# Decoder layer on eight cores: first rotation in two PSUM banks, alternate key and query blocks, output tiles over six steps

### Which function is being tuned?

```python
def _L0_attn_ref(x, Wq, bq, Wk, bk, Wv, bv, W0, b0):
    q = rope(x @ Wq + bq)          # pairs of columns turned by a cos and a sin table
    k = rope(x @ Wk + bk)
    v = x @ Wv + bv
    qh, kh, vh = heads(q), heads(k), heads(v)
    attn = softmax(qh @ kh.T / sqrt(32))
    return merge(attn @ vh) @ W0 + b0
...
x = layernorm(x + _L0_attn_ref(x, ...))
x = layernorm(x + _L0_xattn_ref(x, ctx, ...))
x = layernorm(x + _L0_ffn_ref(x, ...))
```

### Which lines change?

The units alternate key and query blocks (k0, q0, k1, q1, ...) in place of pairs. POOL keeps the product with cos, into a second buffer, while DVE makes the shuffle, the product with sin and the sum in one of two PSUM banks (O_ACC, S_ACC). The low parts of the weight blocks k1 to k3 and q1 to q3 and of the value weights move from DVE to POOL. Loads go in order of use without a wait for x; the first keys and queries are stacked while later units are made. The first 12 value products go from ahead of the lead into it. The rows of ones come by DMA rather than from a POOL memset, and 5 warm-up matmuls more run at the start and 4 within unit 0. In both attentions, products of the output tiles 0 to 3 with groups 0 and 1 are spread over steps 10 to 15 by a table.

```diff
--- before.py
+++ after.py
...
-WARM_UP = 8
+WARM_UP = 13
...
+
+
+FILL = {10: ((0, 0),), 11: ((1, 0),), 12: ((2, 0), (3, 0)), 13: ((0, 1),), 14: ((1, 1), (2, 1)), 15: ((3, 1),)}
...
         def unit_place(layer, i):
-            return ("kkqqkkqq"[i], i % 2 + 2 * (i // KT)) if layer == SELF else ("kq"[i // KT], i % KT)
+            return ("kq"[i % 2], i // 2) if layer == SELF else ("kq"[i // KT], i % KT)
         def k_raw(i):
-            return (raw if i < 2 else prob[:, 0])[:, i].rearrange("p (k m) -> p k m", k=KT)
+            return (raw if i < 2 else prob[:, 2])[:, i].rearrange("p (k m) -> p k m", k=KT)
         def out_tile(layer, t):
@@ -261,8 +265,11 @@
             if layer == CROSS:
                 return parts_of(layer, i)[1].bitcast(F32), None
-            buf = values if i % 4 < 2 else prob[:, 2]
-            return buf[:, 2 * (i % 2)], buf[:, 2 * (i % 2) + 1]
+            return values[:, i % 2], values[:, 2 + i % 2]
+
+        def rotor(i):
+
+            return (O_ACC, S_ACC)[i % 2]
...
-                    sp.wait_ge(k_lo_done, 2)
+                    sp.wait_ge(block_lo["k"][0], 1)
+                    sp.wait_ge(block_lo["k"][1], 1)
...
@@ -334,39 +344,40 @@
                 else:
                     sp.dma_start(q_raw[:, i], d["a_wq"][:, :, cols]).then_inc(q_raw_in[i], 16)
+            sp.dma_start(x_raw[:, 0], d["xT"][0]).then_inc(x_in[0], 16)
             load_block("k", 0)
-            for k in range(KT):
+            for k in range(1, KT):
                 sp.dma_start(x_raw[:, k], d["xT"][k]).then_inc(x_in[k], 16)
-            load_block("k", 1)
-            sp.dma_start(tables[0], d["rotary"][0]).then_inc(table_in[0], 16)
             sp.dma_start(b_qk[:, 1], d["a_bk"]).then_inc(small_in, 16)
             sp.dma_start(b_qk[:, 0], d["a_bq"]).then_inc(small_in, 16)
-            sp.dma_start(b_v[:, :], d["a_bv"]).then_inc(small_in, 16)
-            load_block("q", 0)
-            load_block("q", 1)
-
-            sp.wait_ge(x_lo_done, KT)
-            load_block("k", 2)
-            load_block("k", 3)
-            sp.dma_start(tables[1], d["rotary"][1]).then_inc(table_in[1], 16)
-            load_block("q", 2)
-            load_block("q", 3)
-            for t in range(2, KT):
+            for t in range(KT):
+                if t:
+                    load_block("k", t)
+                load_block("q", t)
                 sp.dma_start(tables[t], d["rotary"][t]).then_inc(table_in[t], 16)
             load_raw("v0", d["a_wv"])
-            sp.dma_start(o_raw[:, :], d["a_bo"]).then_inc(bo_in, 16)
...
+
+            stack_first_keys(SELF, 0, range(2))
+            stack_queries(SELF, 0, range(2))
+            stack_first_keys(SELF, 0, (2,))
+            stack_queries(SELF, 0, (2,))
+            sp.wait_ge(const_ready, 8)
+            sp.dma_start(k_stack[96:98, :, :].bitcast(F32),
+                         inv_sum[0:2, :].unsqueeze(1).broadcast_to([2, H, S])).then_inc(ones_rows, 16)
+
+            sp.wait_ge(cos_done, UNITS // 2)
+            sp.wait_ge(sin_done, UNITS // 2)
+            sp.dma_start(acc[:, :, :], d["a_wo"]).then_inc(o_raw_in, 16)
+            stack_queries(SELF, 0, range(FIRST, NC))
+            sp.dma_start(b_v[:, :], d["a_bv"]).then_inc(b_v_in, 16)
             stack_keys(SELF, range(FIRST, NC))
-            stack_queries(SELF, 0, range(FIRST, NC))
-
-            sp.wait_ge(cos_done, UNITS)
-            sp.wait_ge(sin_done, UNITS)
-            sp.dma_start(acc[:, :, :], d["a_wo"]).then_inc(o_raw_in, 16)
             stack_first_keys(SELF, 1)
             max_rows(SELF, 0)
             stack_queries(SELF, 1, range(1))
+
+            sp.wait_ge(cos_done, UNITS)
+            sp.wait_ge(sin_done, UNITS)
+            sp.dma_start(o_raw[:, :], d["a_bo"]).then_inc(bo_in, 16)
...
-            pool.wait_ge(const_ready, 7)
-            pool.memset(k_stack[96:128, :, :].bitcast(F32), 1.0).then_inc(ones_rows, 1)
-            pool.wait_ge(ones_rows, 1)
+            pool.memset(inv_sum[0:2, :], 1.0).then_inc(const_ready, 1)
...
-            def rotate(i):
+            def times_cos(i):
+
                 t = unit_place(SELF, i)[1]
                 pool.wait_ge(table_in[t], 16)
-                pool.wait_ge(swapped, i + 1)
-                w, w2 = work_of(SELF, i)
-                pool.tensor_tensor(w, w, tables[t][:, 0], ALU.mult).then_inc(cos_done, 1)
-                pool.tensor_tensor(w2, w2, tables[t][:, 1], ALU.mult).then_inc(sin_done, 1)
...
+                pool.wait_ge(g_evac, GI["unit", SELF, i] + 1)
+                if i >= 2:
+
+                    pool.wait_ge(turned_unit, i - 1)
+                w, w_cos = work_of(SELF, i)
+                pool.tensor_tensor(w_cos, w, tables[t][:, 0], ALU.mult).then_inc(cos_done, 1)
+
+            def block_low(which, i):
+
+                pool.wait_ge(block_hi[which][i], 1)
+                hi, lo = w_hi[SLOT[which + "0"]], w_lo[SLOT[which + "0"]]
+                src = k_raw(i) if which == "k" else q_raw[:, i]
+                cols = slice(P * i, P * i + P)
+                pool.tensor_tensor(lo[:, :, cols], src, hi[:, :, cols], ALU.subtract).then_inc(block_lo[which][i], 1)
...
-            for i in range(UNITS):
-                rotate(i)
-            for i in range(DVE_UNITS, UNITS):
-                low_unit(SELF, i)
+            times_cos(0)
+            block_low("k", 1)
+            times_cos(1)
+            block_low("q", 1)
+            block_low("k", 2)
+            times_cos(2)
+            block_low("q", 2)
+            times_cos(3)
+            block_low("k", 3)
+            times_cos(4)
+            block_low("q", 3)
+            times_cos(5)
+            split_low("v0", 0, 1)
+            times_cos(6)
+            split_low("v0", 1, 3)
+            times_cos(7)
+            split_low("v0", 3, KT)
...
-                if layer == SELF and i >= 4:
-
-                    act.wait_ge(unit_split, i - 3)
+                if layer == SELF and i >= 2:
+
+                    act.wait_ge(swapped, i - 1)
+                    act.wait_ge(cos_done, i - 1)
...
                 if i == 0:
                     act.wait_ge(x_lo_done, KT)
-                act.activation(parts_of(SELF, i)[0], work_of(SELF, i)[0], ACT.Identity).then_inc(part_hi_done, 1)
+                act.activation(parts_of(SELF, i)[0], rotor(i)[:, :], ACT.Identity).then_inc(part_hi_done, 1)
...
+            x_high(0)
+            block_high("k", 0)
+            for k in range(1, KT):
+                x_high(k)
+            block_high("q", 0)
+            act.wait_ge(small_in, 32)
+            unit(SELF, 0)
+            block_high("k", 1)
+            unit(SELF, 1)
+            round_unit(0)
+            block_high("q", 1)
+            block_high("k", 2)
+            unit(SELF, 2)
+            round_unit(1)
+            block_high("q", 2)
+            unit(SELF, 3)
+            round_unit(2)
+            block_high("k", 3)
+            unit(SELF, 4)
+            round_unit(3)
+            block_high("q", 3)
+            unit(SELF, 5)
+            round_unit(4)
+            split_tile("v0", 0)
+            unit(SELF, 6)
+            round_unit(5)
+            for k in range(1, KT):
+                split_tile("v0", k)
+            unit(SELF, 7)
+            round_unit(6)
+            round_unit(7)
             value(SELF, 0)
-            round_unit(UNITS - 1)
             value(SELF, 1)
-            value(SELF, 2)
             act.wait_ge(o_raw_in, 16)
             for k in range(KT):
                 act.activation(w_hi[SLOT["o0"]][:, k], acc[:, k], ACT.Identity).then_inc(o0_hi, 1)
+            value(SELF, 2)
...
                 dve.wait_ge(g_evac, GI["unit", SELF, i] + 1)
                 link(dve.tensor_copy(pause[:, 1:2], pause[:, 0:1]))
-                w, w2 = work_of(SELF, i)
-                dve.stream_shuffle(w2, w, [r ^ 1 for r in range(32)]).then_inc(swapped, 1)
+                dve.stream_shuffle(rotor(i)[:, :], work_of(SELF, i)[0], [r ^ 1 for r in range(32)]).then_inc(swapped, 1)
+
+            def times_sin(i):
+
+                t = unit_place(SELF, i)[1]
+                dve.wait_ge(table_in[t], 16)
+                dve.wait_ge(swapped, i + 1)
+                dve.tensor_tensor(rotor(i)[:, :], rotor(i)[:, :], tables[t][:, 1], ALU.mult).then_inc(sin_done, 1)
             def rotated(i):
-                w, w2 = work_of(SELF, i)
+
                 dve.wait_ge(cos_done, i + 1)
                 dve.wait_ge(sin_done, i + 1)
-                dve.tensor_tensor(w, w, w2, ALU.add).then_inc(turned_unit, 1)
+                dve.tensor_tensor(rotor(i)[:, :], rotor(i)[:, :], work_of(SELF, i)[1], ALU.add).then_inc(turned_unit, 1)
             def low_unit(i):
+
+                which, mt = unit_place(SELF, i)
                 dve.wait_ge(part_hi_done, i + 1)
+                if which == "k":
+
+                    dve.wait_ge(block_lo["q"][mt], 1)
                 hi, lo = parts_of(SELF, i)
```

(164 more changed lines are left out.)

### Where does the old version spend its time?

The page is one execution under the profiler, slowest core; times in us unless marked ns, Lnnn a source line. Parts: engine busy times, 40 slices in busy tenths (PEclk is TensorE's granted clock), DMA queues, the critical chain, the costliest instruction groups (busy, mean ns, idle before and its releaser), DMA issues.

```text
span 284.1 us, 3505 instructions; the slowest of 8 cores (276.1 to 284.1 us)
## 1 busy us (share of the span) xinstructions
PE 245.7 (86%) x1162; PEld 148.8 (52%) x1162; DVE 207.1 (73%) x259; ACT 145.4 (51%) x269; POOL 153.8 (54%) x158
## 2 busy tenths in 40 slices
PE   5997945996956999989999897999999997997891
PEld 4675823873422443534488775864444453545641
DVE  1488999886599399798569614895779898355862
ACT  3444441306451566687348632347676664824553
POOL 8266676606790159938008601802995992706622
PEclk9996895898695999999999999999999999999997
DMA  5988644999920000400610897957000000000003
GB/s 130 280 242 270 141 95 101 191 234 232 276 72 2 0 2 2 150 0 2 250 46 0 193 256 178 212 129 177 11 0 6 1 2 2 0 0 1 2 1 148
DMA packets 15330, 28.69 MB, mean 101 GB/s; under 512 B 4464, under 2 KB 8816, under 8 KB 14416
## 3 DMA queue, kind: packets, MB, share of 16 engines
q1 hardware_dynamic: 15312, 28.47, 38.2%
HBM read 14.70 MB, written 1.05 MB: 55 GB/s over the span
## 4 chain that ended last, share of the span: by engine, by line
PE 40%; DVE 18%; POOL 16%; issue 10%; DMA 8%; SPq 4%; ACT 3%; POOLq 0%; DVEq 0%
PE g L1141 6%; POOL acc L480 6%; PE x L1158 6%; PE g L1265 5%; PE x L1234 5%; PE o_acc L1181 5%; PE g L1126 5%; POOL acc L473 5%; PE s_acc L1197 4%; DMA prob<-a_wq 3%; DVE res L1028 3%; DVE w_lo L813 2%; DMA prob<-xT 2%; DVE values L827 2%; SPq L310 2%
## 5 line engine op out<-in xcount | busy, mean ns | idle before, releaser
L847 DVE TENSOR_REDUCE neg_max<-x 128x2 f32<-128x1024 f32 x64 | 75.7, 1214 | 25.0 <-PE x L1158 24.8
L652 ACT ACTIVATE prob<-g 128x512 f32<-128x512 f32 x128 | 69.6, 597 | 46.4 <-PE g L1265 45.3
L473 POOL TENSOR_TENSOR acc<-prob 128x512 f32<-128x512 f32 x32 | 42.1, 1346 | 39.5 <-PE s_acc L1197 23.2
L1265 PE MATMUL g<-q_stack,k_stack 98*128 98x512 f32 x128 | 47.9, 448 | 2.7 <-DMA q_stack<-neg_rows 2.2
L1158 PE MATMUL x<-k_stack,q_stack 96*128 96x512 f32 x128 | 41.2, 425 | 8.9 <-DVE neg_max L847 6.9
L1265 PEld LDWEIGHTS g<-q_stack,k_stack 98*128 98x128 f32 x128 | 22.9, 195 | 37.6 <-ACT prob L652 27.6
L1181 PE MATMUL o_acc<-prob,values 128*32 128x512 f32 x256 | 35.8, 633 | 0.3
L1158 PEld LDWEIGHTS x<-k_stack,q_stack 96*128 96x128 f32 x128 | 24.8, 202 | 17.3 <-DVE neg_max L847 9.8
L480 POOL TENSOR_TENSOR acc<-acc,prob 128x512 f32<-128x512 f32 x18 | 25.4, 1443 | 0.0
L1126 PE MATMUL g<-x_hi,w_hi 128*128 128x512 f32 x48 | 21.1, 440 | 4.1 <-ACT prob L580 2.1
L492 POOL TENSOR_TENSOR ln<-bn_mv,eps 128x1 f32<-128x1 f32 x12 | 2.7, 228 | 35.3 <-DVE bn_mv L934 35.3
(11 more groups left out here) (169 smaller groups left out, 459.4 us busy)
## 6 DMA issues: line engine op xcount, KB each, us to landing
k_stack<-prob SPq DMA_DIRECT2D x36, 128.0 KB, 2.6
q_stack<-o_hi SPq DMA_DIRECT2D x16, 128.0 KB, 3.2
q_stack<-acc SPq DMA_DIRECT2D x14, 128.0 KB, 2.3
k_stack<-prob SPq DMA_DIRECT2D x6, 256.0 KB, 3.7
prob<-xT SPq DMA_DIRECT2D x4, 256.0 KB, 5.8
acc<-rotary SPq DMA_DIRECT2D x2, 512.0 KB, 8.0
prob<-a_wq SPq DMA_DIRECT2D x4, 256.0 KB, 8.0
res<-rotary SPq DMA_DIRECT2D x2, 512.0 KB, 10.8
```

The source lines that it names most:

```text
L473: pool.tensor_tensor(acc[:, c], prob[:, slot_of(KT * g), c], prob[:, slot_of(KT * g + 1), c], ALU.add).then_inc(acc_added, 1)
L652: act.activation(prob[:, slot_of(n), c], G[i % NG][:, :], ACT.Exp, scale=SCALE).then_inc(g_evac, 1)
L847: dve.reduce_max(neg_max[:, a % 2, col:col + 2], X[n % NX][:, :].rearrange("p (t k) -> p t k", t=2), AX.X, negate=True).then_inc(x_done, 1)
L1265: pe.matmul(g_bank(("score", layer, n, c))[:, :], k_stack[0:98, slot, P * kt:P * kt + P], q_stack[0:98, slot, :], start=True, stop=True).t ...
```

### What were the times without the change?

| | before |
|---|---|
| median of 3 runs | 287.45 us (284.15 to 289.41) |
| profiled execution, its own time | 285.92 us |
| its span, slowest core | 284.1 us (cores 276.1 to 284.1) |
| PE busy | 245.7 us, 86% |
| DVE busy | 207.1 us, 73% |
| POOL busy | 153.8 us, 54% |
| ACT busy | 145.4 us, 51% |
| maxima of scores on DVE, 128x1024 | 64 of 1214 ns |

### What did the forecast say?

Ahead of the first attention DVE set the end; after the change POOL is the limit, with attention at about 52 us against 68.1. Sum: 287.45 - 16 + 1 = about 272.5 us, 267 to 279 in 8 of 10 cases.

### Faster or slower?

New time over old: 0.950, so faster.

The changed kernel takes 273.12 us (median of 4 runs, 269.34 to 276.18); the kernel before took 286.45 us on the same occasion (4 runs, 284.15 to 289.41). The ratio is 0.950, 95% interval 0.943 to 0.957: faster by 5%. A ratio with its interval compares undisturbed executions alone, while a median takes all, those that run some per cent longer too. The profiled execution took 271.89 us, its slowest core spans 270.1 us against 284.1. DVE is busy for 189.7 us (207.1 before), POOL for 142.1 (153.8), PE for 242.9 (245.7).

A forecast was written before the change was run, and what follows sets the result against it.

The forecast's parts named there:

- Main cause: Stage before first attention: DVE's adds and splits of SBUF operands take 1.77 us beside POOL, 0.70 with one PSUM operand.
- The chain before: Kernel before, ahead of first attention: chain stays on DVE from x's split at 10.6 us to last value-weight split at 47.4.
- The unit stage: Units and value splits: POOL is the limit, 18 operations of 1.26 to 1.5 us, done near 37 instead of 47.4.
- The lead: From the splits' end at 37 us to the turn of maxima: eight reductions of 1.21, about 9.7 us; turn near 47.
- From turn to attention: Ahead of first attention: turn near 47 us, attention at about 52 against 68.1, a gain of 16.
- After attention's start: Both attentions and what follows keep their rates; later loads and shared POOL/DVE additions may take back 1 or 2 us.
- The output tiles: Both attentions, later steps: spreading the output tiles is worth under 1 us either way.

### Why was the prediction right, and where its steps missed?

The forecast was 272.5 us (267 to 279), by a gain of 16 us at the start of the first attention of which about 1 would be given back. The kernel took 273.12 us, against 286.45 for the kernel before. The main cause was right. That the time came out within 1 us is in part luck: in the mean of the eight cores, as in all that follows where no core is named, attention began 9.6 us earlier and not 16, and 3.5 us more were gained behind it where 1 was to be lost.

**Main cause: right.** The forecast said that DVE's adds and splits in the stage of rotation were long because POOL was at work on SBUF, and that operands in PSUM would free them. In the trace DVE's sum fell from 1.77 to 0.70 us, POOL's product with cos from 1.55 to 1.30, DVE's time per unit from 4.53 to 2.96, and the turn of the maxima came 12.5 us earlier. With the shuffle, the product and the sum put into SBUF and nothing else of the change taken back, the sum took 1.57 to 1.60 us in six of the eight units of the slowest core, a unit took DVE 4.65, the turn fell back to 62.2 us and the kernel took 285.54 us, at a ratio of 1.008 to the kernel before: the whole gain was gone. With the rotation alone changed, in PSUM and with the product with sin and the last two low parts moved from POOL to DVE, the kernel took 278.86 us, at a ratio of 0.979 to the kernel before, where the whole change has 0.950, and its end came 6.4 us earlier, not 13.1: two fifths to half of the gain by itself. The trace shows the mechanism in starts and ends: with the rotation in SBUF, a DVE product with two SBUF operands that began 0.08 us after a POOL split ended 0.55 us after it, 1.75 us long, and the POOL product behind it was 0.44 us longer. The shuffle, with one SBUF operand, stayed between 0.69 and 0.77 in all of them. The Trainium skill (SBUF — State Buffer, Who interferes with whom) states that a VectorE instruction with two SBUF inputs contends with a GpSimd instruction that reads SBUF, that one with at most one SBUF input, outside the performance modes that use both ports, does not, and that the shared ports are an exclusive lock. By that rule the sum with one operand in PSUM is free of POOL; the trace agrees, with 0.70 us beside a POOL product of 1.30.

**The chain before: misread.** The forecast had the chain of the kernel before stay on DVE from 10.6 us, when x is split, to 47.4. On its slowest core the first 11 us of that are the issue of loads that SyncE held back until x was split, and the transfer of one of them, a query block:

```profile
12.90 8.98 DMA prob<-a_wq
...
22.56 0.92 DVE w_lo L995
```

So the forecast priced the loads' new order at nothing of its own. With the old order of loads, and the rest of the change kept, the kernel took 279.87 us, with the turn 4.3 us later and the end 5.9. A part of this is TensorE's clock, which was granted at 0.50 to 0.72 of full speed on five cores from 15.5 to 20 us, and a part comes later: ACT waited 3.3 us, in place of 1.2, for the second layer's key weights.

**The unit stage: the size was right, the limit misnamed.** The forecast held POOL for the limit, with 18 operations of 1.26 to 1.5 us, and the stage's end near 37 us. DVE's last sum ended at 37.6 us and POOL's last split at 38.1. But on the slowest core POOL was in the chain only twice, at 16.3 and from 35.9 to 38.1 us, with operations of 1.26 to 1.30. The chain was the second key block's load, which landed at 15.56 us and made PE wait 2.1 us, and from 21.4 us on DVE. The forecast had DVE at 2.9 us per unit, beside the limit and not as it; it took 2.96.

**The lead: mis-sized.** The forecast counted eight reductions of 1.21 us to the turn, 9.7 us, which is their busy time on DVE. They took 11.7 us, from 37.5 us, and the turn came at 49.2 where 47 was forecast. PE sets their pace: for each it makes a pair of score products and four value products, in turn, 1.39 us together, as it did before the change. On the slowest core, first before, then after:

```profile
57.41 0.47 PE x L1158 x2
57.88 0.92 PE g L1141 x4
```

```profile
47.44 0.47 PE x L1207 x2
47.92 0.92 PE g L1190 x4
```

**From turn to attention: mis-sized.** The forecast carried over the 5 us of before and put attention at 52 us; it began at 57.4. The stretch measured 8.2 us, against 5.3 before. SyncE, which issues every DMA in the order of its list, was still issuing nine DMAs that stack keys when the rows of maxima were ready: the rows waited 1.3 us for their issue, and then took 6.0 us to land behind the nine, where they took 4.3 before. With the rows sent ahead of the nine they landed in 3.1 us and the stretch was 5.2 us, but SyncE then stood until the rows were ready, the nine began 7.1 us later, the first four steps of attention took 22.7 us instead of 15.5, and the kernel 278.21 us.

**After attention's start: the term was wrong in sign.** The forecast gave back 1 us; 3.5 us more were gained. Of these, 0.9 lie before the second layer's first unit, and they are one core's: there the slowest core of the kernel before lost some 7 us to one long DVE addition (the last section), while its other seven cores take 68.3 us for this stretch, as the eight of the changed kernel do. Another 2.2 lie from there to the second layer's first maxima, and 0.4 behind. The middle stretch took 30.1 us before, 27.9 after, 29.6 with the rotation alone changed, and 28.2 to 28.4 with the rotation in SBUF, the old loads, the old tiles or the rows sent first. Some 1.8 of its 2.2 us are one wait, in which PE stands ahead of these maxima until the queries' stacks have landed: 2.3 us before, 0.5 after, 2.3 with the rotation alone changed, 0.8 to 1.0 in the other four. These stacks are issued behind a load of 1 MB, which took 7.8 us to land before and 6.4 after. So neither the rotation nor the loads nor the tiles make it; which of the rest does (the order of the units, stacks or value products) stays open.

**The output tiles: right.** Their spread over six steps was priced at under 1 us. Steps 10 to 14 of the first attention, which it touches, sum to 18.7 us after and 18.3 before, and with the tiles put back the kernel took 272.81 us, though without an interval.

The order of the units, the splits moved to POOL, the earlier stacking, the value products in the lead and the added warm-up matmuls were not taken back one by one. With the rotation in SBUF all of them together, and the loads with them, gained nothing; what each is worth beside the rotation in PSUM is not shown.

### What carries over to other kernels?

When VectorE and GpSimd work side by side, look for VectorE instructions with two SBUF operands that are more than twice as long as the same shape elsewhere; keep one operand in PSUM, where banks are free, before moving work between engines. Price a stage by the distance from start to start in the trace, not by an engine's busy time: here eight reductions of 1.21 us took 11.7. The gain of such a stage then runs into the next thing that was hidden behind it, here one queue that issues every DMA in order: list what that queue has still to issue when the stage ends earlier. A new order in such a queue has to be judged by all who wait behind it, since what is pulled ahead pushes back the rest, by its own wait too.

### What did the runs show beyond the expected?

A VectorE instruction that waits for GpSimd seems able to wait for several of its instructions in a row; the starts and ends say so, and no run isolates it. On the slowest core of the kernel before, the timelines of DVE and POOL show the first addition of a bias to res:

```profile
78.43 7.76 DVE L1028 TENSOR_TENSOR res<-res,o_raw 128x512 f32<-128x512 f32 x1
```

```profile
78.19 5.02 POOL L480 TENSOR_TENSOR acc<-acc,prob 128x512 f32<-128x512 f32 x4
83.13 2.51 POOL L433 TENSOR_TENSOR w_lo<-raw,w_hi 128x512 fp32r<-128x512 f32 x2
```

Its shortest fellow took 0.67 us. This one ended 0.55 us after six POOL operations that followed each other without a gap. It is rare: on that core alone in the kernel before, on one core with the rotation in PSUM alone (7.81 us), on one with the tiles as before (8.71 us), and on none in the profile of the changed kernel, whose longest took 1.83. In the kernel before, that core began the second layer at 143.2 us, the other seven between 133.9 and 137.0. In each of the three profiles the core that it strikes is the slowest, but by no more than 0.7 to 1.7 us, so that much of the time at most is its doing there. Why it strikes one core and not the others was not tried.
